# Edge placement: key rows from DRAM, paired streams, a slot ring of eight, flips one step ahead

## The edit

Each step's keys came to all partitions as eight matmuls that broadcast a key column; now the keys are flipped once ahead, stored in DRAM by step, and two steps' rows at a time are loaded onto all partitions, in two buffers. The one-hots of two streams lie beside each other, padded to 64, so that one weight load serves two streams, for the flip and for the histogram, and one look-up matmul reads two streams. The histogram and the flip of step i+1 come before the end of step i; the rank operations of step i+1 stand between the operations of step i that depend on each other. The slot numbers have a ring of eight steps; GpSimd itself now waits for the scatters of four steps before. The tables behind the slot numbers are reckoned with a different constant, which saves one small operation.

```diff
+KC = 2
+SR = 8
...
-            key_16 = sb(st, "key_16", [EP, ET], F16)
+            key_rows = sb(st, "key_rows", [EP, 2, KC * NS * EP], F16)
+            key_16, keys_t = key_rows[:, 0, 0:ET], key_rows[0:SC // 2, 1, 0:2 * NS * EP].rearrange("p (c e) -> p c e", c=2)
...
+            base = sb(st, "base", [P, 4, 2, 2, NB])
...
+            one_bs = hot_bs[:, :, :, :].rearrange("p r b j -> p (r b j)")[:, 0:2 * NS * 64].rearrange("p (r s b) -> p r s b", r=2, s=NS)
+            one_bd = hot_bd[:, 0, :, :].rearrange("p b j -> p (b j)").rearrange("p (r s b) -> p r s b", r=2, s=NS)
...
+            one_bsT = sb(st, "one_bsT", [P, 2, 4 * EP])
+            lower = sb(st, "lower", [EP, EP], F16)
...
-            slot_all = sb(st, "slot_all", [P, 4, NS], I32)
+            slot_all = sb(st, "slot_all", [P, SR, NS], I32)
...
+                    t(many([lambda e, c=c, s=s: e.matmul(bank(2 * c + s // 4)[0:SC // 2, (s % 4) * EP:(s % 4 + 1) * EP],
+                                                         key_16[:, s * SC + c * SC // 2:s * SC + (c + 1) * SC // 2], ident_h[:, :], start=True, stop=True)
+                            for c in range(2) for s in range(NS)])),
+                    a(many([lambda e, c=c, h=h: e.copy(keys_t[:, c, h * 4 * EP:(h + 1) * 4 * EP], bank(2 * c + h)[0:SC // 2, 0:4 * EP])
+                            for c in range(2) for h in range(2)])),
...
+                if name == "scalar":
+                    e.wait_ge(order, count[0])
+                    for c in range(2):
+                        e.dma_start(KEYS[c * SC // 2:(c + 1) * SC // 2, :], keys_t[:, c, :]).then_inc(s_kept, 16)
...
+                for s in range(1, NS):
+                    steps.append(v(lambda e, s=s: e.tensor_tensor(earlier[:, s, :], earlier[:, s - 1, :], hist[:, s - 1, :], ALU.add)))
+                for s in range(2):
+                    rows = slice(64 * s, 64 * s + NB)
+                    steps.append(v(lambda e, s=s, rows=rows: e.tensor_copy(base[rows, :, s, 0, :], earlier[:, s::2, :])))
+                    steps.append(v(lambda e, s=s, rows=rows: e.tensor_copy(base[rows, :, s, 1, :], before.unsqueeze(1).broadcast_to([NB, 4, NB]))))
...
             def place_edges():
 
                 by_stream = lambda arr: arr[:, :].rearrange("p (s i) -> p s i", s=NS)
-                keyT, bsT, found_ps, hist_ps = bank(0, 2), bank(2, 2), bank(2, 2), bank(4)
-                at4 = lambda s, w: (s // 4) * 512 + (s % 4) * w
+                found_ps, bsT = bank(0, 2), bank(2)[:, 0:4 * EP]
+                hist_ps = lambda i: bank(3 + i % 2)[:, 0:8 * NB].rearrange("p (q s b) -> p q s b", q=4, s=2)
+                pair_of = lambda hots, i, q: hots[:, i % 2, 2 * q:2 * q + 2, :].rearrange("p s b -> p (s b)")
 
                 if name == "sync":
-                    for b in range(2, ITER // JB):
-                        load_edges(b)
+                    e.wait_ge(s_kept, 32)
+                    for c in range(ITER // KC):
+                        if c >= 2:
+                            e.wait_ge(s_rank, KC * (c - 1))
+                        e.dma_start(key_rows[:, c % 2, :], KEYS[c * KC:(c + 1) * KC, :].rearrange("i e -> (i e)").partition_broadcast(EP)).then_inc(s_keys[c % 2], 16)
+                        if c % 4 == 3 and (c + 5) // 4 < ITER // JB:
+                            load_edges((c + 5) // 4)
 
                 if name == "tensor":
-                    def compare_keys(i):
-                        e.wait_ge(s_rank, i)
-                        for s in range(NS):
-                            o, col = at4(s, EP), s * SC + i
-                            last = e.matmul(keyT[0:EP, o:o + EP], key_16[:, col:col + 1].broadcast_to([EP, EP]), ident_h[:, :], start=True, stop=True)
-                        last.then_inc(s_keys, 1)
-
-                    def flip_sources(i):
+                    def flip_and_count(i):
                         e.wait_ge(s_hot, i + 1)
-                        e.wait_ge(s_dve, i)
-                        for s in range(NS):
-                            o = at4(s, EP)
-                            last = e.matmul(bsT[0:NB, o:o + EP], one_bs[:, i % 2, s, :], ident_16[:, :], start=True, stop=True)
+                        if i:
+                            e.wait_ge(s_bst, i)
+                        if i >= 2:
+                            e.wait_ge(s_looked, i - 1)
+                        for q in range(4):
+                            sources = pair_of(one_bs, i, q)
+                            e.matmul(bsT[:, q * EP:(q + 1) * EP], sources, ident_16[:, :], start=True, stop=True)
+                            last = multiply_again(hist_ps(i)[:, q, :, :].rearrange("p s b -> p (s b)"), sources, pair_of(one_bd, i, q), start=True, stop=True)
                         last.then_inc(s_flat, 1)
-
-                    def count_step(i):
-                        for s in range(NS):
-                            e.matmul(hist_ps[0:NB, s * NB:(s + 1) * NB], one_bs[:, i % 2, s, :], one_bd[:, i % 2, s, :], start=True, stop=True)
 
                     def find_bases(i):
                         e.wait_ge(s_bst, i + 1)
-                        for s in range(NS):
-                            o = at4(s, 2 * NB)
-                            last = e.matmul(found_ps[0:EP, o:o + 2 * NB], one_bsT[:, s, :], base[:, s, :, :].rearrange("p a b -> p (a b)"), start=True, stop=True)
+                        if i:
+                            e.wait_ge(s_looked, i)
+                        for q in range(4):
+                            o = (q // 2) * 512 + (q % 2) * 4 * NB
+                            last = e.matmul(found_ps[0:EP, o:o + 4 * NB], one_bsT[:, i % 2, q * EP:(q + 1) * EP], base[:, q, :, :, :].rearrange("p s a b -> p (s a b)"),
+                                            start=True, stop=True)
                         last.then_inc(s_found, 1)
 
+                    flip_and_count(0)
                     for i in range(ITER):
-                        compare_keys(i)
+                        find_bases(i)
                         mlp_step(i + LEAD, "flip", READY)
                         mlp_step(i + LEAD - 1, "hide", READY)
-                        flip_sources(i)
+                        if i + 1 < ITER:
+                            flip_and_count(i + 1)
                         mlp_step(i + LEAD - 2, "multiply", READY)
-                        count_step(i)
-                        find_bases(i)
 
                 if name == "scalar":
+                    def take_sources(i):
+                        e.wait_ge(s_flat, i + 1)
+                        if i >= 2:
+                            e.wait_ge(s_found, i - 1)
+                        e.copy(one_bsT[:, i % 2, :], bsT).then_inc(s_bst, 1)
+
+                    take_sources(0)
                     for i in range(ITER):
-                        e.wait_ge(s_flat, i + 1)
-                        for h in range(2):
-                            last = e.copy(one_bsT[:, 4 * h:4 * h + 4, :].rearrange("p s e -> p (s e)"), bsT[0:NB, h * 512:h * 512 + 4 * EP])
-                        last.then_inc(s_bst, 1)
                         mlp_step(i + LEAD, "take", READY)
+                        if i + 1 < ITER:
+                            take_sources(i + 1)
                         mlp_step(i + LEAD - 1, "activate", READY)
                         mlp_step(i + LEAD - 2, "assemble", READY)
 
@@ -805,45 +834,68 @@
                     iota49 = iota_f[0:EP, 0:NB].unsqueeze(1).broadcast_to([EP, NS, NB])
 
                     def make_hots(i):
+                        if i >= 2:
+                            e.wait_ge(s_flat, i - 1)
                         bsv = by_stream(bs_16)[:, :, i:i + 1].broadcast_to([EP, NS, NB])
                         bdv = by_stream(bd_16)[:, :, i:i + 1].broadcast_to([EP, NS, NB])
                         e.scalar_tensor_tensor(home[:, i % 2, :], by_stream(bs_16)[:, :, i], float(NB * P), by_stream(bd_16)[:, :, i], ALU.mult, ALU.add)
-                        e.tensor_tensor(one_bs[:, i % 2], iota49, bsv, ALU.is_equal)
+                        e.tensor_tensor(one_bs[:, i % 2, :, 0:NB], iota49, bsv, ALU.is_equal)
                         e.tensor_tensor(one_bd[:, i % 2], iota49, bdv, ALU.is_equal).then_inc(s_hot, 1)
 
+                    def rank_stream(i, s):
+                        if s == 0 and i % KC == 0:
+                            e.wait_ge(s_keys[i // KC % 2], 16 * (i // KC // 2 + 1))
+                        o = (i % KC) * NS * EP + s * EP
+                        last = e.scalar_tensor_tensor(junk[:, s * EP:(s + 1) * EP], key_rows[:, i // KC % 2, o:o + EP], key_f[:, s * SC + i:s * SC + i + 1], lower[:, :],
+                                                      ALU.is_equal, ALU.mult, accum_out=rank[:, i % 2, s:s + 1])
+                        if s == NS - 1:
+                            last.then_inc(s_rank, 1)
+
                     make_hots(0)
+                    make_hots(1)
+                    for s in range(NS):
```

(123 more changed lines are left out.)

3 lines of the change are left out of this document (1 added, 2 removed).

## The computation

```python
gate = _silu(edge_attr @ F1W + F1b) @ F2W + F2b            # gate of every edge, from 40 attributes
msg = gate * h[dst] * (cw * mj)[:, None]
agg = jax.ops.segment_sum(msg, src, num_segments=N)
...
for i in range(L):                                          # four layers over the same edges
    score = (qi * kj).sum(-1) + 0.1 * (edge_attr * qi[:, :RBF]).sum(-1) + logm[dst]
    smax = jax.ops.segment_max(score, src, num_segments=N)
    alpha = es / (denom[src] + 1e-10)
    aggi = jax.ops.segment_sum(alpha[:, None] * m, src, num_segments=N)
...
h = (1.0 - ALPHA) * m + ALPHA * x                           # five steps over the graph, after the layers
```

## Baseline

| what | before |
|---|---|
| median of three runs | 9399.21 us (9379.77 to 9406.38) |
| the profiled execution, its own time | 9410.01 us |
| its span | 9408.1 us |
| PE busy / weight loads | 77% / 69% |
| VectorE (DVE) busy | 65% |
| ScalarE (ACT) busy | 49% |
| GpSimd (POOL) busy | 59% |
| the costliest group: the 1,600 scatters of placement (L856) | 1587.8 us busy, 992 ns each; 1475.6 us idle before them |

### One profiled run, no edit

How to read it: one execution, slowest core, us unless ns; L and a number is a source line. 1 busy time by engine, 2 the same in 40 slices (tenths; PEclk the granted TensorE clock), 3 DMA queues, 4 the chain that set the end, 5 groups by cost and what they waited for, 6 DMA issues and landing times. The chain is left out here.

```text
span 9408.1 us, 308193 instructions
## 1 busy us (share of the span) xinstructions
PE 7287.4 (77%) x150556; PEld 6470.4 (69%) x97734; DVE 6092.2 (65%) x15859; ACT 4655.4 (49%) x14834; POOL 5525.0 (59%) x7877
## 2 busy tenths in 40 slices
PE   5555555555555588888869997999799979997998
PEld 5444444444444588888858886888688868886998
DVE  5555555544455588888878886888688868884111
ACT  0111111111111377777748885888588858882000
POOL 2255555555555566666648884888588858881000
PEclk9766666666666799999979997999799979997999
DMA  9411111111111377777637763777377737773565
GB/s 376 169 39 40 39 43 41 38 37 36 38 38 34 114 233 228 231 233 227 223 124 232 236 220 113 232 232 230 106 237 234 234 101 235 235 236 152 242 247 216
DMA packets 690225, 1540.99 MB, mean 164 GB/s; under 512 B 90636, under 2 KB 394132, under 8 KB 684315
## 3 DMA queue, kind: packets, MB, share of 16 engines
q1 hardware_dynamic: 629373, 1438.50, 45.2%
q0 software_dynamic: 52768, 77.90, 2.7%
q10 hardware_dynamic: 6654, 4.72, 0.2%
HBM read 1101.49 MB, written 419.29 MB: 162 GB/s over the span
## 5 line engine op out<-in xcount | busy, mean ns | idle before, releaser
L856 POOL DMA_INDIRECT edge_records<-rec_space,slot_all x1600 | 1587.8, 992 | 1475.6 <-DVE slot_all L846 1018.3
L1839 ACT ACTIVATE vals<-carry_h,weight 128x49 f32<-128x49 f32 x9604 | 2320.8, 326 | 6.4
L414 PE MATMUL psum<-TT,hd_t 128*128 128x97 bf16 x9604 | 1377.9, 208 | 129.0 <-DMA hs_t<-one_hots 122.9
L408 PE MATMUL psum<-TT,hd_t 128*128 128x97 bf16 x19208 | 1442.2, 208 | 0.0
L798 ACT COPY one_bsT<-psum 49x500 f32<-49x500 f32 x400 | 207.9, 568 | 2310.2 <-remote 1324.4
L782 PE MATMUL psum<-base,one_bsT 49*125 49x98 f32 x3200 | 572.7, 351 | 979.2 <-ACT one_bsT L798 625.5
L414 PEld LDWEIGHTS psum<-TT,hd_t 128*128 128x128 fp8e4 x9604 | 937.6, 98 | 430.1 <-issue 142.7
L782 PEld LDWEIGHTS psum<-base,one_bsT 49*125 49x125 f32 x3200 | 531.4, 258 | 995.6 <-ACT one_bsT L798 634.1
L1884 POOL TENSOR_TENSOR vals<-vals 128x343 f32<-128x343 f32 x1372 | 1071.7, 781 | 92.9
L1879 POOL TENSOR_TENSOR vals<-vals 128x343 f32<-128x343 f32 x1372 | 1042.5, 760 | 4.6 <-ACT vals L1839 4.6
L408 PE MATMUL psum<-ts,hs_t 128*128 128x49 bf16 x19208 | 920.9, 184 | 0.0
(11 more groups left out here) (344 smaller groups left out, 16657.4 us busy)
## 6 DMA issues: line engine op xcount, KB each, us to landing
AJ<-adjacency SPq DMA_DIRECT2D x35, 5488.0 KB, 16.7
recs<-attributes SPq DMA_DIRECT2D x196, 686.0 KB, 5.6
hs<-one_hots SPq DMA_DIRECT2D x392, 336.0 KB, 3.2
one_hots<-hots SPq DMA_DIRECT2D x343, 336.0 KB, 4.2
edge_records<-zeros SPq DMA_DIRECT2D x49, 2278.5 KB
recs_g<-edge_records SPq DMA_DIRECT2D x343, 325.5 KB, 5.2
recs<-attributes SPq DMA_DIRECT2D x196, 514.5 KB, 3.7
hd_t<-one_hots SPq DMA_DIRECT2D x196, 448.0 KB, 4.7
```

Of the source, the lines that this page charges most:

```text
L408: return e.add_instruction(mybir.InstMatmult(name=nc.get_next_instruction_name(), engine=mybir.EngineType.PE, ldweights=False, start_tenso ...
L414: e.matmul(out, hot, parts[0], start=True, stop=False)
L856: e.indirect_dma_start(REC[:, :], bass.IndirectOffsetOnAxis(ap=slot_all[:, i % 4, s:s + 1], axis=0), rec_rings[:, (i // 2) % 4, s, i % 2, ...
L1839: last = e.activation(vals[:, c, 0, :], carry_h[:, par(back), c, :], ACT.Copy, scale=weight[:, par(back), c:c + 1])
```

## Timing with the edit

The edit saved 2.3% of the run time.

| what | before | after |
|---|---|---|
| median of 8 runs, us | 9399.31 | 9178.25 |
| range, us | 9370.53 to 9442.02 | 9159.51 to 9200.87 |
| ratio after to before | | 0.9768, 95% interval 0.9746 to 0.979 |
| span of the profiled execution, us | 9408.1 | 9157.7 |
| first scatter starts, us | 359.5 | 466.6 |

The change takes 221 us off. In the two profiled executions the last scatter starts 252 us earlier, and the spans differ by 250 us, so nothing of it comes from later stages. Inside placement two terms meet: the 200 steps take 360 us less (2817.4 to 2457.9 us), and they begin 107 us later.

What follows compares the result with a forecast made beforehand. GpSimd, tightest in placement, was to set the pace at 10.3 to 10.8 us a step, from 14.0. From 9,399 us, 660 us saved and 10 to 20 us given back led to 8,750 us, range 8,600 to 9,120.

Steps and rivals of the forecast that it cites:

- 3.3 us saved in each of 200 steps: Placement: a step falls from 14.0 us to 10.3 to 10.8 us, which saves 660 us.
- 10 to 20 us lost ahead of them: Ahead of placement's steps: storing the keys and a later start give back 10 to 20 us.
- GpSimd's 10.2 us a step: Placement: eight scatters a step, each 0.99 us plus 0.3 us to the next, make 10.2 us.
- why every second step stood bare: Placement: GpSimd runs dry after two steps; the next scatter comes 8.8 us after ScalarE's copy of the flipped sources.
- milder miss: Placement: engines still wait until GpSimd's queue is quiet; 12.5 us a step, 9,100 us in all.
- The flips a step ahead: Placement: flip and copy moved a step ahead make slots ready before the wait on older scatters; no separate size given.
- The key rows: Placement: key rows add 250 KB of loads a step to a DMA that is 12% busy.

## Looking back

### Why the prediction was wrong

It said 8,750 us with 8,600 to 9,120 as its range, and 9178.25 us was measured. The direction was right and the gain a third of what it promised. It summed two terms, and both missed: 3.3 us saved in each of 200 steps, 660 us, where the trace has 360, and 10 to 20 us lost ahead of them where it has 107. Together that is about 390 of the 428 us between forecast and measurement; most of the rest is that the two profiled executions lie 250 us apart and the medians 221.

**The main cause: the loop was expected to keep GpSimd fed, and it did not, because TensorE's completions arrive late while GpSimd scatters back to back.** The forecast saw no engine near GpSimd's 10.2 us a step and concluded that GpSimd would set the pace once a step's slots were ready in time. The work was indeed small enough: with half of the scatters left out the same loop ran at 7.4 us a step, and with the rows sent unsorted by plain DMAs of SyncE at 9.0. But in the changed kernel 509 of 856 signals of PE that could be paired came over 1 us late, with a median of 11.4 us and up to 26 us, DVE and ScalarE stood still for them, and GpSimd ran dry after every 8, 16 or 24 scatters for 4.7 us in the mean, 415 us in all. Of these, 403 us lie in gaps in which such a late signal arrives. Taking the dry time off the 2,458 us (and leaving the usual 0.3 us between two scatters) gives about 2,070 us, an estimate of 10.35 us a step, as forecast. With plain DMAs in place of the scatters none of 972 signals was late, and none of 714 with four scatters a step instead of eight. Plain traffic is not the cause: no signal was late while the grid was being cleared at up to 397 GB/s.

**The step that failed** is the reading of why every second step stood bare. The forecast had the right rows: ScalarE's copy of the flipped sources, 2.4 us after the last scatter. It named no releaser for this copy. The only wait on scatters that it reckoned with was the program's own, on older scatters (the ring of records), and it held that slot numbers written ahead of that wait would be ready in time. The wait that counted was another. The copy needs only PE's flips; these ended at 1994.19 us and their semaphore rose at 2008.91, when the scatters had landed. The row named the releaser as "remote" and not as a DMA, and the record copies ahead of it in ScalarE's program, which do wait for scatters, had run by 1989.08. Both could be seen before. The forecast did name "engines still wait until GpSimd's queue is quiet" as its milder miss, at 12.5 us a step; the trace has 12.29. It gave that too little weight, and 9,100 us as its time, 78 us under the measured one, as it left out the late start.

**The flips a step ahead were counted as a gain and were a loss.** With the flip, the histogram and the copy back in their own step, and all else of the change kept, the kernel took 9059.56 us, 119 us less than with the lead. Its steps hang on one chain of 11.6 us, longer than GpSimd's 10.2 us; so GpSimd pauses in each step, in 163 of its 180 runs of scatters after just eight, and far fewer of the signals that can be paired are late (75 of 583). With the lead GpSimd is full for 16 or 24 scatters, and then dry for 3.3 us in the mean after 16 and 7.1 us after 24. That the pause is what spares the signals is not shown. The run of half the scatters agrees. But where GpSimd waited for the landing of its own last step, and so paused for 2.6 us after each eight, 284 of 793 signals were still over 1 us late. Only their size was small, at most 3.7 us, and that wait cost more than it gave (9258.72 us).

**The late start was mis-sized.** The forecast gave 10 to 20 us for storing the keys; the first scatter came 107 us later. Neither the store nor the loads of the keys did it, but four small copies of 0.6 us placed on ScalarE, in a chain that waits for each of its steps, while ScalarE was held by issuing loads until 145.9 us. With them on DVE alone the first scatter went out 96 us earlier, and the kernel took 9088.75 us.

**What was right.** The key rows came in time: DVE waited 6 us for them in a millisecond. DVE has 6.6 us of work a step and PE 5.6, where the forecast had 7.2 and under 7.8. A scatter kept its 0.99 us. The Trainium skill, "SBUF — State Buffer", section "SBUF: two separate sides", warns that some DVE operations keep GpSimd from writing the descriptors of its DMAs. Here 120 of the 1,600 scatters take over 1.1 us instead of 0.97, and each of them lies beside DVE's one-hot of the targets; that this lock is the reason no run shows. The mean stays at 988 ns.

**What the gain came from.** The steps took 360 us less although the lead cost time. The ring of eight slot numbers gave nothing: with four the kernel took 9180.99 us. What remains as a cause is the shorter work of PE (458 us a millisecond for 81 steps, against 552 for 71) and the ranks between dependent operations of DVE; neither was tried by itself. In what way they shorten the dry time is argued, not shown. What inside the chip holds the completions is open too.

### What to carry to other kernels

When an engine waits, compare the end of what it needs with its own start before choosing the wait to remove: if they lie 15 us apart and no DMA is named, a shorter or earlier chain will not help as much as the rows suggest. Keeping GpSimd full of indirect DMAs is no goal in itself where the next step needs TensorE: here a schedule with a pause of 1.6 us in each step beat one that ran full and then dry. And a small operation put on an engine that is issuing DMAs onto full queues can cost that engine's whole backlog, 96 us here.

### What the runs showed of the hardware

- While GpSimd issues indirect DMAs in a run, completions of TensorE reach other engines up to 26 us late in placement, and 36.8 us late in one case beside the gathers ahead of it. Of the 509 late ones of the changed kernel 211 came while scatters were going out (39 of them not before the next run of scatters had begun), and the other 298 at most 3.8 us after the end of the last scatter of the run. Signals of TensorE in attention, where GpSimd computes and plain DMAs move 204 and 233 GB/s, are never over 0.02 us late.
- Signals of DVE can be late as well: 61 of 143 for finished slot numbers in the changed kernel, by up to 5.4 us, and none of 148 in the kernel before.
- It needs more than scatters in groups: 800 scatters in groups of four (5.1 us each) with pauses of 2.4 us between the groups left all of 714 paired signals in time. In the kernel before, however, signals were late within 4 us of the start of a run of scatters (190 of the 194 whose matmuls ended 2 to 4 us after it); in the kernel without the lead 16 of 455 were late within a run of 8, and with GpSimd waiting for its own landings 158 of 476. What decides this was not found.
- ScalarE needed 53 us to issue two loads while the grid was being cleared, and did nothing else in that time.
